# Where VectorE's loop turns, and three smaller edits, in a kernel that runs an ODE beside a mixture of experts

## The chip, the core and the metric

The kernel runs on one core of a Trainium2 chip. The metric is the time in microseconds (us) of one execution on the device. Its engines are named as the profile names them: PE (TensorE), DVE (VectorE), ACT (ScalarE), POOL (GpSimd), SP (SyncE, which here only issues transfers).

## The reference, cut to what matters

The input x has 16 images of 16 x 16 positions with 128 channels. Four residual blocks follow each other, each on a normalized x: an attention with global descriptors, a mixture of 8 experts (the top 2 count), a grouped 3 x 3 convolution, and an ODE solved along each image's positions:

```
t = t + _L0_ffn_ref(_ln_t(t))        # out += (gelu(xt @ W1[e] + b1[e]) @ W2[e] + b2[e]) * scores[:, e]
x = x + _L1_conv_ref(_ln_c(x))       # 3x3, 8 groups
t = t + _L1_ffn_ref(_ln_t(t))        # the ODE:
    f = lambda z: tanh(tanh(z @ W1.T + b1) @ W2.T + b2) @ W3.T + b3
    k1 = f(y); k2 = f(y + dt/2 k1); k3 = f(y + dt/2 k2); k4 = f(y + dt k3)
    y = y + dt (k1 + 2 k2 + 2 k3 + k4) / 6        # 255 steps, one after the other
```

The ODE starts from each image's first position alone. So once that position's values are known the 255 steps can run from there, and the experts, the statistics of the next normalization and the convolution are needed only for the output.

## The kernel before, in words

After a prologue (loading, attention, normalization, gating) every engine runs its own part of one long chain of 255 steps. A step has four stages (j = 0 to 3), and a stage has two layers, HA and HB, so a step has 8 layers. **A layer** goes round three engines: PE multiplies (L614 with the low halves of the fp16 weights, L620 with the high ones) into two banks; DVE adds the halves up in each bank (`tensor_reduce`, L1224); ACT takes tanh twice (L926 to fp16, L927 to fp32); DVE forms the low half of the result (L1234); PE starts the next layer as soon as the first L926 is there. The constants of the ODE are added by small products with an identity (`inject`, L605).

The rest of the work is put beside the steps. **A round** is two steps, so 16 layers; the gap ahead of each layer is a **place**, numbered 0 to 15 from the round's start, and a function `beside(slot)` says what each engine does there. In the expert rounds there are 64 rounds, one for each pair of a tile of 512 tokens and an expert; PE's 24 wide products of 512 columns (L669) are spread over places 1 to 15 by the table `PER_SLOT`; place 0 has none. ACT does the gelu at places 2 to 9 (L899), POOL forms the low halves (L383) and adds the result to x (L388). DVE does the rest: it copies the next expert's first bias at place 12 (B1E, L1170), takes the finished result out of PE's bank in four pieces of 128 columns at places 1 to 4 of the next round (L1178), and copies the next second bias at place 7 of the next round (B2E, L1182). SP fetches the next scores when all pieces are out.

After the expert rounds comes one step alone, then 8 rounds of statistics, 16 rounds of convolution, 4 steps with part of the output, and 73 plain steps. In those last stages PE fills places with a wide product whose result nobody reads (`keep_clock`, L676).

Each engine runs its queue in the order in which it is written; the engines meet at semaphores. Each stage is a loop on every engine (`Fori`), whose body is one round (the first of the 64 expert rounds stands ahead of the loop): 62 times the expert loop branches back at the end of place 15, behind the last DVE instruction of the second step (L1265). Statistics branches back 7 times and convolution 15 times. In the plain steps the body is one step. What a wait compares with is worked out in registers by the engine's own queue; where it hangs on the loop's counter that is a row called REGISTER_ALU, or ISA where several of them are fused.

## Time and profile before

| what | us |
|---|---|
| median of three runs | 2964.03 (2962.12 to 2967.22) |
| the profiled execution's own time | 2960.89 |
| its span, first to last instruction | 2959.0 |
| busy: PE, DVE, ACT, POOL | 2844.7, 2364.2, 1411.4, 590.9 |
| prologue, up to the first expert round | 189.85 |
| 64 expert rounds | 1403.74 |
| the step alone | 11.01 |
| statistics (8 rounds) | 178.47 |
| convolution (16 rounds) | 344.79 |
| the 4 steps with output | 42.80 |
| 72 of the 73 plain steps | 768.74 |

The stages are stretches of the trace between starts of ACT's first tanh. Busy times of PE overlap its own pipeline, so 96% of the span says only that PE seldom stands still. In the timeline rows below each row gives start, duration, engine, line and operation; a row that merges several instructions of one line has their count behind an x, and brackets give the idle time ahead of it and what ended it.

### The profile page before, as it was taken

To read this page: it belongs to the slowest core of one execution; us is meant where nothing else is said; L and a number is where in the kernel's file an instruction comes from. 1 tells how busy PE (TensorE), PEld (TensorE's weight loads), DVE (VectorE), ACT (ScalarE), POOL (GpSimd) and SP (SyncE) were. 2 spreads that over 40 slices of the span, in tenths; PEclk is the share of its full clock that TensorE was granted. 3 is DMA by queue.
4 is the path that set the end of the run, shared out by engine and by line. 5 is a ranking of instruction groups with operands and counts; after the bars stand their busy time and mean duration, and the time that the engine had idled before them with its cause. 6 is when DMAs were issued, how large, how long until landed. Compare 5 with 4: busy or idle time off the path is not lost.

```text
span 2959.0 us, 197476 instructions
## 1 busy us (share of the span) xinstructions
PE 2844.7 (96%) x76930; PEld 2323.3 (79%) x76930; DVE 2364.2 (80%) x12900; ACT 1411.4 (48%) x8958; POOL 590.9 (20%) x903
## 2 busy tenths in 40 slices
PE   7789999999999999999999999999999999999998
PEld 3478888888888888888888887888888888888887
DVE  4668888888888888888888887888888888888887
ACT  5455555555555555555554444444333333333333
POOL 5023233232332332323322001111100000000000
PEclk9779999999999999999999999999999999999999
DMA  3000000000000000000000000000000000000000
GB/s 115 0 11 12 11 14 11 11 14 11 12 13 11 14 11 11 14 11 13 12 11 9 0 0 1 0 0 0 4 11 0 0 0 0 0 0 0 0 0 14
DMA packets 21975, 28.13 MB, mean 10 GB/s; under 512 B 4384, under 2 KB 12896, under 8 KB 21544
## 3 DMA queue, kind: packets, MB, share of 16 engines
q1 hardware_dynamic: 21928, 27.48, 3.0%
q8 instruction: 33, 0.54, 0.1%
q14 instruction: 14, 0.11, 0.0%
HBM read 25.24 MB, written 2.23 MB: 9 GB/s over the span
## 4 chain that ended last, share of the span: by engine, by line
PE 80%; DVE 10%; ACT 5%; issue 3%; SPq 0%; DVEq 0%; DMA 0%; ACTq 0%; POOLq 0%; POOL 0%
PE PSUM L614 29%; PE PSUM L620 25%; PE PSUM L669 12%; PE PSUM L605 5%; DVE PSUM L1224 5%; PE PSUM L676 3%; ACT HA L926 3%; DVE HB L1234 1%; ACT PSUM L927 1%; PE PSUM L706 1%; PE PSUM L641 1%; DVE YB L1212 1%; PE PSUM L452 1%; PE PSUM L645 0%; PE PSUM L484 0%
## 5 line engine op out<-in xcount | busy, mean ns | idle before, releaser
L1224 DVE TENSOR_REDUCE PSUM<-PSUM 128x32 f32<-128x64 f32 x4080 | 866.4, 231 | 179.0 <-PE PSUM L620 150.4
L614 PEld LDWEIGHTS PSUM<-HA,RL 128*128 128x128 f16 x16320 | 554.9, 96 | 322.7 <-ACT HA L926 319.3
L927 ACT ACTIVATE PSUM<-PSUM 128x32 f32<-128x32 f32 x4080 | 788.4, 195 | 0.0
L614 PE MATMUL PSUM<-HA,RL 128*128 128x16 f16 x16320 | 718.2, 170 | 42.7 <-ACT HA L926 18.9
L926 ACT ACTIVATE HA<-PSUM 128x32 f16<-128x32 f32 x2040 | 403.9, 200 | 737.5 <-DVE PSUM L1224 737.4
L926 ACT ACTIVATE HB<-PSUM 128x32 f16<-128x32 f32 x2040 | 403.6, 199 | 712.4 <-DVE PSUM L1224 712.3
L614 PE MATMUL PSUM<-HB,RLU 128*128 128x16 f16 x16320 | 717.4, 170 | 5.0
L620 PE MATMUL PSUM<-HA,RH 128*128 128x32 f16 x16320 | 650.9, 177 | 0.0
L620 PE MATMUL PSUM<-HB,RHU 128*128 128x32 f16 x16320 | 650.1, 177 | 0.0
L614 PEld LDWEIGHTS PSUM<-HB,RLU 128*128 128x128 f16 x16320 | 551.9, 96 | 67.3 <-ACT HB L926 1.8
L620 PEld LDWEIGHTS PSUM<-HA,RH 128*128 128x128 f16 x16320 | 564.0, 96 | 0.0
L620 PEld LDWEIGHTS PSUM<-HB,RHU 128*128 128x128 f16 x16320 | 563.3, 96 | 0.0
L1234 DVE TENSOR_TENSOR HB<-PSUM,HB 128x32 f16<-128x32 f32 x2040 | 388.7, 191 | 169.6 <-ACT PSUM L927 156.5
L1234 DVE TENSOR_TENSOR HA<-PSUM,HA 128x32 f16<-128x32 f32 x2040 | 388.8, 191 | 149.9 <-ACT PSUM L927 119.8
L383 POOL TENSOR_TENSOR G<-G 128x512 f16<-128x512 f32 x256 | 296.3, 1158 | 698.9 <-ACT G L899 698.9
L899 ACT ACTIVATE G<-PSUM,B1E 128x512 f16<-128x512 f32 (+1 forms) x512 | 356.4, 696 | 0.9
L375 POOL TENSOR_TENSOR AI<-VS,AI 128x64 f16<-128x64 f32 x255 | 78.0, 306 | 1183.8 <-DVE VS L1248 1178.2
L676 PE MATMUL PSUM<-CKL,CKH 128*128 128x512 f16 x744 | 281.5, 378 | 0.0
L669 PE MATMUL PSUM<-NHL,W1HL 128*128 (+1 forms) x768 | 257.1, 390 | 0.0
L669 PE MATMUL PSUM<-G,W2HL 128*128 128x512 f16 x768 | 248.3, 377 | 0.0
L605 PE MATMUL PSUM<-CI,IDV 128*128 128x64 f16 x2040 | 225.8, 192 | 10.9
L605 PEld LDWEIGHTS PSUM<-CI,IDU 128*128 128x128 bf16 x1530 | 147.7, 97 | 86.1 <-issue 5.0
(227 smaller groups left out, 3051.2 us busy)
## 6 DMA issues: line engine op xcount, KB each, us to landing
G<-scores SPq DMA_DIRECT2D x64, 256.0 KB, 3.1
N<-in_x SPq DMA_DIRECT2D x8, 256.0 KB, 4.6
NHL<-in_w SPq DMA_DIRECT2D x1, 2048.0 KB, 10.1
STF<-in_w SPq DMA_DIRECT2D x1, 2048.0 KB, 14.7
out<-W2HL SPq DMA_DIRECT2D x8, 256.0 KB, 2.3
G<-in_r SPq DMA_DIRECT2D x1, 1024.0 KB, 5.3
R1K<-in_r SPq DMA_DIRECT2D x1, 256.0 KB, 2.8
R3F<-in_r SPq DMA_DIRECT2D x1, 256.0 KB, 5.5
```

The source lines that it names most:

```text
L375: g.tensor_tensor(AI[:, :, 1], VS[:, :].rearrange("p (m b) -> p m b", m=MC), AI[:, :, 0], ALU.subtract).then_inc(rk_ai, 1)
L383: g.tensor_tensor(GL[:, m], GF[:, m % 2], GH[:, m], ALU.subtract).then_inc(mo_lo, 1)
L605: mm(PP[lay][h][:, 0:W], ident[:, :], what[:, 2 * h:2 * h + 2], start=start, stop=False)
L614: mm(out[m // 2][:, 2 * B * (m % 2):2 * B * (m % 2) + B], lo[:, k, m], src[:, k, 0], start=False, stop=False)
L620: t = mm(out[m // 2][:, bass.ts(m % 2, 2 * B)], hi[:, k, m], src[:, k], start=False, stop=(stop and m % 2 == 1 and k == 3))
L669: t = mm(out[:, :], w, v, start=start, stop=stop)
L676: mm(PS[7][:, :], CKH[:, 0:128], CKL[:, 0:TILE], start=True, stop=True)
L899: A(GF[:, m % 2] if full else GH[:, m], PS[5 + m % 2][:, :], ACT.Gelu, bias=B1E[:, m:m + 1], scale=1.0 / SCALE_M).then_inc(mo_f if full el ...
L926: A(hi[:, 2 * h:2 * h + 2, 0], src, ACT.Tanh, scale=1.0 / scale).then_inc(rk_hi, 1)
L927: A(full, src, ACT.Tanh, scale=1.0 / scale).then_inc(rk_f, 1)
L1224: v.tensor_reduce(bank[:, SUM:SUM + 2 * B].rearrange("p (m b) -> p m b", m=2), bank[:, 0:4 * B].rearrange("p (m c b) -> p m b c", m=2, c=2 ...
L1234: TT(hi[:, sl, 1], full, hi[:, sl, 0], ALU.subtract).then_inc(rk_lo, 1)
```

## The change

Four edits. `rounds` and `part` cut DVE's three loops of rounds so that their bodies run from place 11 of one round to place 10 of the next (`EDGE = 11`); the first 11 places of the first round and the last 5 of the last stand ahead of and behind each loop. PE, ACT and POOL keep their loops. `PIECES` is 3 (176, 168 and 168 columns, at places 1 to 3), the B1E copy moves from place 12 to place 11, the B2E copy from place 7 to place 9. PE gets a wide product in place 0 of each expert round, whose result nobody reads. And the expert's address is asked for once a round (`pe.snap`) rather than at each product.

```
--- before.py
+++ after.py
@@ -63,7 +63,9 @@
 
 ACT_ORDER = {2: (0, False), 3: (0, True), 4: (1, False), 5: (1, True), 6: (2, False), 7: (2, True), 8: (3, False),
              9: (3, True)}
-BIAS_SLOT, ACC_SLOT, PIECES, SCALE_SLOT = 12, SLOTS + 1, 4, SLOTS + 7
+BIAS_SLOT, ACC_SLOT, PIECES, SCALE_SLOT = 11, SLOTS + 1, 3, SLOTS + 9
+PIECE_AT = (0, 176, 344, TILE)
+EDGE = 11
 
 S_TAIL = 1 + SPG * GROUPS
 S_STAT = S_TAIL + 1
@@ -645,9 +647,15 @@
                     t = mm(PK[:, 0:B], RL3[:, k], HSS[:, k, 0], start=False, stop=(k == MC - 1))
                 t.then_inc(rk_k, 1)
 
+            at = [0, 0]
+
             def expert(g, slot):
 
                 first = isinstance(g, int) and g == 0
+                if slot == 0:
+                    mm(PS[6][:, :], CKH[:, 0:128], CKL[:, 0:TILE], start=True, stop=True)
+                    at[0] = (g % NE) * MC if isinstance(g, int) else pe.snap((g % NE) * MC)
+                    at[1] = g // NE if isinstance(g, int) else pe.snap(g // NE)
                 if slot == SLOTS // 2 and not first:
                     pe.wait_ge(mo_y, PIECES * g)
                 for lay, m, k in PE_ORDER[slot] if slot < SLOTS else ():
@@ -655,7 +663,7 @@
                         if k == 0 and m >= 2:
                             pe.wait_ge(mo_f, MC * g + m - 1)
                         w = (W1L if k == 1 else W1H)
-                        v = (NL if k == 2 else NH)[:, bass.ts(g // NE, TILE)]
+                        v = (NL if k == 2 else NH)[:, bass.ts(at[1], TILE)]
                         out, start, stop = PS[5 + m % 2], k == 0, k == 2
                     else:
                         if k == 0:
@@ -665,7 +673,7 @@
                         w = (W2L if k == 1 else W2H)
                         v = (GL if k == 2 else GH)[:, m]
                         out, start, stop = PS[7], m == 0 and k == 0, m == MC - 1 and k == 2
-                    w = w.rearrange("p e m n -> p (e m) n")[:, bass.ds((g % NE) * MC + m, 1)].squeeze(1)
+                    w = w.rearrange("p e m n -> p (e m) n")[:, bass.ds(at[0] + m, 1)].squeeze(1)
                     t = mm(out[:, :], w, v, start=start, stop=stop)
                     if k == 2 and lay == 0:
                         t.then_inc(mo_h, 1)
@@ -1174,7 +1182,7 @@
                         dve.wait_ge(b2e, g + 1)
                         dve.wait_ge(mo_acc, g + 1)
                         dve.wait_ge(sc_in, 16 * g + 16)
-                    c = bass.ts(h, TILE // PIECES)
+                    c = slice(PIECE_AT[h], PIECE_AT[h + 1])
                     STT(TMP[:, c], PS[7][:, c], B2E[:, :], SC[:, c], ALU.add, ALU.mult).then_inc(mo_y, 1)
                 if slot == SCALE_SLOT and not last:
                     dve.wait_ge(mo_y, PIECES * (g + 1))
@@ -1215,9 +1223,11 @@
                 dve.wait_ge(rk_yd, s)
                 TT(YB[:, :], PS[4][:, B:2 * B], YB[:, :], ALU.add).then_inc(rk_y, 1)
 
-            def step(s, first, beside=lambda slot: None, r=0):
+            def step(s, first, beside=lambda slot: None, r=0, layers=range(8)):
                 for j in range(4):
                     for lay, hi in ((0, HA), (1, HB)):
+                        if 2 * j + lay not in layers:
+                            continue
                         for h in range(2):
                             bank = PSUM[:, 2 * lay + h]
                             dve.wait_ge(rk_p, count(s, j, lay, h))
@@ -1268,16 +1278,31 @@
                         beside(8 * r + 2 * j + lay)
 
             step(0, True)
-            moe_round(step, expert, -1, late=False)
-            with dve.Fori(0, GROUPS - 1) as i:
-                moe_round(step, expert, i)
+
+            def part(s, beside, begin, end):
+                for r in range(2):
+                    inside_step = range(max(begin - 8 * r, 0), min(end - 8 * r, 8))
+                    if len(inside_step):
+                        step(s + r, False, beside, r, inside_step)
+
+            def rounds(start, count, beside):
+                part(start, beside(0, True), 0, EDGE)
+                with dve.Fori(0, count - 1) as i:
+                    part(start + 2 * i, beside(i, False), EDGE, SLOTS)
+                    part(start + 2 * (i + 1), beside(i + 1, False), 0, EDGE)
+                part(start + 2 * (count - 1), beside(count - 1, False), EDGE, SLOTS)
+
+            def experts_beside(g, opening):
+                def beside(slot):
+                    if slot < EDGE and not opening:
+                        expert(g - 1, slot + SLOTS)
+                    expert(g, slot)
+                return beside
+
+            rounds(1, GROUPS, experts_beside)
             moe_tail(step, expert)
-            with dve.Fori(0, NT) as t:
-                for r in range(2):
-                    step(S_STAT + 2 * t + r, False, lambda slot, t=t: statistics(t, slot), r)
-            with dve.Fori(0, B) as t:
-                for r in range(2):
-                    step(S_CONV + 2 * t + r, False, lambda slot, t=t: conv(t, slot), r)
+            rounds(S_STAT, NT, lambda t, opening: lambda slot: statistics(t, slot))
+            rounds(S_CONV, B, lambda t, opening: lambda slot: conv(t, slot))
             with dve.Fori(S_OUT, STEPS) as s:
                 step(s, False)
             dve.wait_ge(rk_s, 4 * STEPS)
```

What this does to the order of instructions, first on DVE. The expert loop's end before (place 14's last instruction to the branch; the loop's head, place 0's reduce, follows the branch):

```order
L1252 SCALAR_TENSOR_TENSOR UT<-PSUM,UT 128x4x16
L1223 REGISTER_ALU
L1224 TENSOR_REDUCE PSUM<-PSUM 128x32
L1234 TENSOR_TENSOR HB<-PSUM,HB 128x2x16 x2
L1263 REGISTER_ALU
L1264 TENSOR_TENSOR HSS<-PSUM,FS 128x4x16
L1265 TENSOR_TENSOR PSUM<-PSUM,FS 128x64
L1272 REGISTER_ALU
L1272 COMPARE_AND_BRANCH
```

And the expert loop's end now (place 9 to the branch behind place 10; the head is place 11's reduce):

```order
L1268 COPY FS<-PSUM 128x64
L1188 REGISTER_ALU
L1190 REGISTER_ALU
L1190 COPY B2E<-B 128x1
L1233 REGISTER_ALU
L1234 TENSOR_REDUCE PSUM<-PSUM 128x32
L1244 TENSOR_TENSOR HA<-PSUM,HA 128x2x16 x2
L1253 REGISTER_ALU
L1254 SCALAR_TENSOR_TENSOR VS<-PSUM,VS 128x64
L1290 REGISTER_ALU
L1290 COMPARE_AND_BRANCH
```

The branch left the end of the round, where two instructions stand behind the pair on HB, for a place with one instruction behind the pair on HA; the B2E copy came to place 9.

On DVE, place 4 and the start of place 5 before, with the fourth piece (L1178):

```order
L1234 TENSOR_TENSOR HA<-PSUM,HA 128x2x16 x2
L1246 REGISTER_ALU
L1247 SCALAR_TENSOR_TENSOR AI<-PSUM,VS 128x4x16
L1248 SCALAR_TENSOR_TENSOR VS<-PSUM,VS 128x64
L1178 SCALAR_TENSOR_TENSOR G<-PSUM,B2E,G 128x128
L1223 REGISTER_ALU
L1224 TENSOR_REDUCE PSUM<-PSUM 128x32
```

And now, from the third piece at place 3 on:

```order
L1186 SCALAR_TENSOR_TENSOR G<-PSUM,B2E,G 128x168
L1233 REGISTER_ALU
L1234 TENSOR_REDUCE PSUM<-PSUM 128x32
L1244 TENSOR_TENSOR HA<-PSUM,HA 128x2x16 x2
L1256 REGISTER_ALU
L1257 SCALAR_TENSOR_TENSOR AI<-PSUM,VS 128x4x16
L1258 SCALAR_TENSOR_TENSOR VS<-PSUM,VS 128x64
```

Place 4 has no piece any more, and the one ahead of it is 40 columns wider.

On PE, the head of the expert loop before, places 0 and 1:

```order
L743 ISA
L605 MATMUL PSUM<-CI,IDV 128x64 x2
L624 ISA
L614 MATMUL PSUM<-HA,RL 128x16 x8
L626 REGISTER_ALU
L614 MATMUL PSUM<-HA,RL 128x16 x5
L620 MATMUL PSUM<-HA,RH 128x32 x12
L669 ISA x2
L669 MATMUL PSUM<-NHL,W1HL 128x512
L669 ISA
```

And now:

```order
L751 ISA
L607 MATMUL PSUM<-CI,IDV 128x64 x2
L656 MATMUL PSUM<-CKL,CKH 128x512
L626 ISA
L616 MATMUL PSUM<-HA,RL 128x16 x8
L628 REGISTER_ALU
L616 MATMUL PSUM<-HA,RL 128x16 x5
L622 MATMUL PSUM<-HA,RH 128x32 x12
L677 ISA x2
L677 MATMUL PSUM<-NHL,W1HL 128x512
L677 ISA
```

The wide product came to place 0; the register rows ahead of the first expert products at place 1 stand where they stood, with the same count.

## Rows read from the trace of the kernel before

**Rows 1.** Chain of waits, 1000 to 1024 us (expert rounds): shares by line

```profile
by line: PE PSUM L614 29.5%; PE PSUM L620 26.1%; PE PSUM L669 21.7%; PE PSUM L605 5.3%; DVE PSUM L1224 4.0%; issue 3.4%; DVE HB L1234 2.0%; ACT HA L926 1.7%; ACT PSUM L927 1.7%; DVE PSUM L1265 1.4%; DVEq L1272 1.3%; PE PSUM L641 0.8%; DVE H
```

**Rows 2.** ACT's timeline, the same round: first tanh of places 15, 0, 4, 5, 7, 8

```profile
1000.03 0.20 ACT L926 ACTIVATE HB<-PSUM 128x32 f16<-128x32 f32 x1 [0.92 <-DVE PSUM L1224]
...
1001.50 0.20 ACT L926 ACTIVATE HA<-PSUM 128x32 f16<-128x32 f32 x1 [0.98 <-DVE PSUM L1224]
...
1006.94 0.20 ACT L926 ACTIVATE HA<-PSUM 128x32 f16<-128x32 f32 x1 [0.27 <-DVE PSUM L1224]
...
1008.34 0.20 ACT L926 ACTIVATE HB<-PSUM 128x32 f16<-128x32 f32 x1 [0.34 <-DVE PSUM L1224]
...
1011.01 0.20 ACT L926 ACTIVATE HB<-PSUM 128x32 f16<-128x32 f32 x1 [0.28 <-DVE PSUM L1224]
...
1012.42 0.20 ACT L926 ACTIVATE HA<-PSUM 128x32 f16<-128x32 f32 x1 [0.35 <-DVE PSUM L1224]
```

**Rows 3.** DVE's timeline, the same round: places 15, 0, 2, 4, 7 and 10

```profile
1000.79 0.22 DVE L1265 TENSOR_TENSOR PSUM<-PSUM,FS 128x64 f32<-128x64 f32 x1
1001.23 0.36 DVE L1224 TENSOR_REDUCE PSUM<-PSUM 128x32 f32<-128x64 f32 x2 [0.22 <-PE PSUM L620]
...
1005.03 0.34 DVE L1178 SCALAR_TENSOR_TENSOR G<-PSUM,B2E,G 128x128 f32<-128x128 f32 x1
1005.34 0.43 DVE L1224 TENSOR_REDUCE PSUM<-PSUM 128x32 f32<-128x64 f32 x2
...
1007.83 0.34 DVE L1178 SCALAR_TENSOR_TENSOR G<-PSUM,B2E,G 128x128 f32<-128x128 f32 x1
1008.09 0.36 DVE L1224 TENSOR_REDUCE PSUM<-PSUM 128x32 f32<-128x64 f32 x2
...
1012.02 0.15 DVE L1182 COPY B2E<-B 128x1 f32 x1
...
1015.74 0.21 DVE L1244 SCALAR_TENSOR_TENSOR VS<-PSUM,VS 128x64 f32<-128x64 f32 x1
1016.18 0.43 DVE L1224 TENSOR_REDUCE PSUM<-PSUM 128x32 f32<-128x64 f32 x2 [0.23 <-PE PSUM L620]
```

**Rows 4.** PE's timeline, the same round: place 0

```profile
1001.34 0.23 PE L605 MATMUL PSUM<-CI,IDV 128*128 128x64 f16 x2
1001.75 0.41 PE L614 MATMUL PSUM<-HA,RL 128*128 128x16 f16 x10 [0.18 <-ACT HA L926]
```

**Rows 5.** DVE's timeline, a plain step: its loop's end and head

```profile
2223.69 0.22 DVE L1265 TENSOR_TENSOR PSUM<-PSUM,FS 128x64 f32<-128x64 f32 x1
2224.00 0.23 DVE L1224 TENSOR_REDUCE PSUM<-PSUM 128x32 f32<-128x64 f32 x1
```

**Rows 6.** PE's timeline, the same plain step's head

```profile
2224.21 0.23 PE L605 MATMUL PSUM<-CI,IDV 128*128 128x64 f16 x2
...
2224.52 0.43 PE L614 MATMUL PSUM<-HA,RL 128*128 128x16 f16 x11
```

**Rows 7.** DVE's timeline, a convolution round: its loop's end and head

```profile
2084.49 0.22 DVE L1265 TENSOR_TENSOR PSUM<-PSUM,FS 128x64 f32<-128x64 f32 x1
2084.95 0.36 DVE L1224 TENSOR_REDUCE PSUM<-PSUM 128x32 f32<-128x64 f32 x2 [0.24 <-PE PSUM L620]
```

**Rows 8.** Stretches (start:end, length, busy of five engines, granted clock, DMA share, GB/s)

```profile
256.25:279.07 22.82, 22.53 (x600) 18.11 (x600) 18.20 (x103) 12.46 (x72) 6.88 (x9) 0.93 0.03 11
258.00:260.00 2.00, 2.00 (x41) 1.48 (x40) 1.22 (x6) 0.49 (x5) 0.00 (x0) 0.50 0.00 0
1505.57:1528.37 22.80, 22.52 (x600) 18.11 (x600) 18.20 (x103) 12.47 (x72) 6.88 (x9) 0.93 0.04 12
1528.37:1550.17 21.80, 21.50 (x600) 17.61 (x600) 18.16 (x103) 12.38 (x72) 6.89 (x9) 1.00 0.05 12
```

**Rows 9.** DMA: queue (packets, MB, share); issue (count, KB, us to landing)

```profile
q8 instruction: 33, 0.54, 0.1%
...
ID<-in_ident SPq DMA_DIRECT2D x1, 64.0 KB, 1.8
```

## The prediction

> **What bounds the kernel now.** I read the chain of waits of one expert round first. Most of it is PE, in small shares on the layers' own lines, but the chain passes through DVE's reduce (L1224) at every layer, and 1.3% of it stands on DVE's queue at L1272, which is the loop itself and no work [rows 1]. So I looked at single layers. ACT's first tanh shows when each layer passes. From place 5 to place 7 two layers take 1011.01 - 1008.34 = 2.67 us, so 1.335 us a layer, which is PE, DVE and ACT one after the other with nothing late [rows 2]. Four intervals of this round are longer: place 15 to 0 takes 1.47, place 4 to 5 takes 1.40, place 7 to 8 takes 1.41 [rows 2], and the fourth (place 1 to 2, on PE) the change does not touch. DVE's rows say why. At place 15 the reduce starts 0.44 us behind L1265, with the loop's branch between them; at place 4 it starts straight behind the fourth piece; at place 7 the B2E copy stands in front of it [rows 3]. A last loss is seen in stretches: a usual round takes 21.80 us at a granted clock of 1.00, but eight rounds of the 64 (the first and the last of them are shown) take about 22.81 at a mean clock of 0.93, and inside such a round there is a stretch at 0.50, which is 1.2 GHz instead of 2.4 [rows 8].
>
> **The loop's branch.** At place 15 the delay is 1.47 - 1.335 = 0.135 us [rows 2]. With the branch moved, place 0's reduce can start on time, so ACT's tanh comes 0.135 earlier, at 1001.365, and PE could start its layer 0.135 before 1001.75, at 1001.615. But PE has a branch of its own there, and its first product (L605) comes only at 1001.34 [rows 4]. In a plain step, where a wide product stands at the same place, the layer starts 2224.52 - 2224.21 = 0.31 us behind L605 [rows 6]. With the new wide product in place 0 the same holds here: the layer starts at 1001.65 at the earliest, not at 1001.615. So 0.10 of the 0.135 is won. The branch is taken 62 times in the expert loop: 62 x 0.10 = 6.2 us. In the convolution the reduce stands 0.46 behind L1265 [rows 7], against 0.31 in a plain step, where the branch costs nothing [rows 5]: 0.15 late, of which PE's branch leaves about 0.12. 15 x 0.12 = 1.8 us. Statistics branches back 7 times; its place 0 already holds a product of 32-bit data that stands behind PE's branch, so PE is the next to be late, and I take nothing of a possible 7 x 0.13 = 0.9.
>
> The branch does not vanish, it now stands between L1244 of place 10 and the reduce of place 11. There the trace has 1016.18 - 1015.74 = 0.44 us [rows 3]: just what the branch took at place 15, and 0.02 less than in the convolution [rows 7]. The 0.44 counts from the start of the last instruction; whether the branch's time really counts from there, or from further up DVE's queue, these rows do not tell, and by the second reading the fit is worse. The bounds are 0 (the reduce cannot start ahead of PE's product, so nothing is won) and 0.13 (as late as now). The nearest row says it fits; I take 0.02 for 62 + 15 + 7 = 84 branches: 1.7 us lost. What is queued behind it is the reduce of place 11, for which ACT and then PE wait.
>
> The Trainium skill, Advanced Engine Details and Errata, section Control Flow Timing, gives about 108 ns for a compare-and-branch. By it the branch would have been hidden at place 15 as well, the moved branch would be worth nothing (no gain of 8.0, no loss of 1.7), and the kernel would come to about 2945. The reduce that starts 0.44 us behind the last instruction in the expert loop, against 0.31 in a plain step [rows 3, 5], says otherwise, so I leave this price out of the sum.
>
> **Pieces and copies.** The fourth piece at place 4 makes the reduce 1.40 - 1.335 = 0.065 late [rows 2]. It goes, in 63 rounds and the single step: 64 x 0.065 = 4.2 us. The columns go to places 1 to 3. A piece of 128 columns holds DVE for 1008.09 - 1007.83 = 0.26 us, and at place 2 there are 1005.34 - 1005.03 = 0.31 [rows 3]. 40 more columns cost between nothing (they fit in the 0.05 that is left) and 40/128 of 0.26, 0.08, which would be 0.03 late. I take 0.01 at each of places 2 and 3: 63 x 2 x 0.01 = 1.3 us lost. The B2E copy leaves place 7, where it makes 1.41 - 1.335 = 0.075 [rows 2]: 63 x 0.075 = 4.7 us. At places 9 and 11, where the copies go, DVE has one instruction of its own behind the pair, as at place 10, where it is idle for 0.23 ahead of the reduce, and a copy lasts 0.15 [rows 3]: nothing. If that cover were gone, the same 0.075 would be paid there. POOL's add and SP's fetch of the scores, which wait for the last piece, can start a place earlier, and PE's wait at place 8 is met sooner; nothing waits for them now, so nothing is won.
>
> **The expert's address.** On PE the rows at place 1 are the same in number and place before and after; the register work was shared between products already. I take 0. One register row more stands at place 8, because 3 x the round is not a number that was there already; it is worth nothing to 0.02 a round, and I take nothing.
>
> **The wide product.** Place 0 is the only place in a round in which PE has nothing wide, and it stands idle for 0.18 us there before the layer [rows 4]. In the slow round that starts at 256.25 the clock is already at 0.50 from 258 to 260, right behind this gap [rows 8]. The plain steps have one wide product in each place and never show it. So I expect the eight drops to go: 8 x (22.81 - 21.80) = 8.1 us. Its cost is in the 0.31 above.
>
> **The sum.** 6.2 + 1.8 + 4.2 + 4.7 + 8.1 = 25.0 won, 1.7 + 1.3 = 3.0 lost: 22.0 us net. The profiled execution took 2960.89 us, so 2938.9. It is 3.1 under the median of 2964.03; from the median the sum gives 2942.0. The runs lie 5 us apart, which would be five drops of the clock; if that is what parts them, the kernel without drops lies by the lower figure. I predict 2940.
>
> **The rivals.** First, the branch is as late at place 11 as it was at place 15. For it: the 0.44 that it needs is all there is. Against it: at place 10 DVE issues one instruction of its own before the branch, at place 15 two. It would cost 84 x 0.13 = 10.9 instead of 1.7, so 2949. Second, the clock still drops, because the product in place 0 is not what was missing. For it: only eight of 64 equal rounds dropped, so the trace does not show the reason directly. Against it: the plain steps. It gives back 8.1: 2948. Both together give 2957.
>
> Third, slower: the moved loops must fetch their code again at the branch. The bodies are as long as before but lie elsewhere, and DVE's code has grown by the peeled parts. The price of a fetch I take from the shortest load shown, 1.8 us from issue to landing [rows 9]. In the convolution loop alone that is 15 x 1.8 = 27, so 2967; in the expert loop 62 x 1.8 = 112, so about 3050. It decides from 25.0/84 = 0.30 us a branch on. Against it: the instruction queue moved 33 packets in the whole execution [rows 9], fewer than the 84 branches of DVE alone, so today's loops of the same length do not fetch. The Trainium skill, Runtime: NRT & Kernel Launch, section Instruction fetch mechanics, says that a taken branch to code outside the small window held on the chip stalls for a fetch; by that rule this rival could be; no row of this trace shows such a stall.
>
> **Chances and range.** The forecast has 0.65, the late branch 0.12, the clock 0.10, both 0.04, the fetch 0.04, and 0.05 is for what I do not see. Without any loss, and with statistics' 0.9, the profile's sum is 2935; with 3 us for the scatter of the runs, 2932 below. Above, the first two rivals (2949, 2948) and the same 3 us: 2952. About 0.2%, 6 us, is what a measurement of this kernel can tell from no change, so faster means under 2958. The forecast, the first two rivals and parts of the rest lie there: 0.91. Within 0.2%: 0.05, half of both rivals together and some of the unseen. Slower: 0.04, the fetch.
>
> **What would show it.** In ACT's first tanhs: place 15 to 0 at 1.37, place 4 to 5 and place 7 to 8 at 1.335, place 10 to 11 at 1.335 to 1.36; a round of about 21.6. In DVE's rows: the reduce of place 11 starts 0.44 to 0.46 behind the last instruction of place 10. In stretches: a clock of 1.00 in every expert round. I am wrong in the branch if place 10 to 11 takes 1.40 or more, in the clock if any round still shows 0.93, and in the pieces if places 2 to 3 or 3 to 4 pass 1.36.

## The result, and the profile after

The changed kernel takes 2952.99 us (median of 6 runs, 2952.21 to 2955.8) against 2963.75 for the kernel before, timed beside it on the same chip: a ratio of 0.9962, 95% interval 0.9952 to 0.9972, so 10.8 us or 0.36% faster. 2940 was forecast, with 2932 to 2952 as the range. The profiled execution took 2953.22 us with a span of 2951.4, where before it was 2960.89 with 2959.0.

The page of the changed kernel: span, busy time by engine, the 40 slices, and the two instruction queues.

```profile
span 2951.4 us, 197650 instructions
...
PE 2847.4 (96%) x76994; PEld 2331.3 (79%) x76994; DVE 2366.2 (80%) x12835; ACT 1417.0 (48%) x8958; POOL 587.9 (20%) x903
...
PEld 3478888888888888888888878888887777777777
DVE  4668888888888888888888878888877777777777
...
PEclk9779999999999999999999999999999999999999
...
q8 instruction: 33, 0.54, 0.1%
q14 instruction: 16, 0.13, 0.0%
```

What to see: the last ten slices, the plain steps, in which the change altered no instruction, stand at 7 for PEld and DVE. The same work in a longer time. The time by stage, read from the starts of VectorE's reduces (steps are counted from 0; the last step is 254), says it in numbers. The columns name the kernels by their runs, which follow below; steps 2 and 3 (21.5 to 21.8 us together) stand in no row.

| stretch, us | before | after | wide_only | edge16 | pad_after | edge10 | best2 |
|---|---|---|---|---|---|---|---|
| start to step 2 | 201.81 | 201.03 | 203.54 | 202.67 | 205.36 | 202.02 | 201.79 |
| steps 4 to 130, expert rounds | 1381.08 | 1364.11 | 1373.68 | 1365.47 | 1362.73 | 1372.36 | 1357.66 |
| 130 to 146, statistics | 173.00 | 174.14 | 173.71 | 174.59 | 173.97 | 173.93 | 173.99 |
| 146 to 178, convolution | 350.26 | 350.17 | 350.52 | 350.48 | 349.11 | 348.59 | 348.61 |
| 178 to 182, output | 42.80 | 43.48 | 42.87 | 43.17 | 42.84 | 42.84 | 42.85 |
| 182 to the last layer, plain | 778.10 | 786.04 | 779.31 | 785.03 | 779.38 | 779.77 | 779.72 |

The expert rounds won 17.0 us. The output and plain steps, whose code the change does not touch, gave 0.7 + 7.9 = 8.6 of it back. Not all of that comes from the change: in wide_only and pad_after the plain steps take 1.2 to 1.3 us more than before with no single place late, some 0.002 us on every layer.

The expert rounds, place by place. A round that answers to [rows 8], and a round of the run that has the wide product alone (stretch, busy of PE, PEld, DVE, ACT, POOL, granted clock, DMA share, GB/s):

```profile
1000.00:1021.65 21.65, 21.52 (x603) 17.74 (x603) 18.22 (x101) 12.46 (x73) 6.83 (x10) 1.00 0.05 12
```
```profile
250.00:271.80 21.80, 21.69 (x603) 17.63 (x601) 18.15 (x104) 12.38 (x72) 6.86 (x10) 1.00 0.04 12
```

Both stand at a granted clock of 1.00, the 2.4 GHz level; before, the round in that place of the span took 22.82 at a mean of 0.93 [rows 8]. None of the 64 rounds is longer than 22.02 us in either kernel. And the two instruction queues moved 33 and 16 packets in the whole execution (33 and 14 before), fewer than the branches of VectorE's cut loops alone: they did not fetch their code again at each branch, so the prediction's third rival did not happen.

VectorE's rows of the changed kernel at place 15 to 0 (what was L1264, L1265, L1224 is now L1274, L1275, L1234) and at place 10 to 11, with the loop's branch now between L1254 and L1234:

```profile
1001.67 0.22 DVE L1274 TENSOR_TENSOR HSS<-PSUM,FS 128x64 f16<-128x64 f32 x1
1001.81 0.22 DVE L1275 TENSOR_TENSOR PSUM<-PSUM,FS 128x64 f32<-128x64 f32 x1
1002.12 0.43 DVE L1234 TENSOR_REDUCE PSUM<-PSUM 128x32 f32<-128x64 f32 x2
...
1005.39 0.39 DVE L1244 TENSOR_TENSOR HA<-PSUM,HA 128x32 f16<-128x32 f32 x2 [0.15 <-ACT PSUM L935]
1005.70 0.21 DVE L1254 SCALAR_TENSOR_TENSOR VS<-PSUM,VS 128x64 f32<-128x64 f32 x1
1006.25 0.36 DVE L1234 TENSOR_REDUCE PSUM<-PSUM 128x32 f32<-128x64 f32 x2 [0.33 <-PE PSUM L622]
```

At place 15 the reduce now follows 0.31 behind L1275 (0.44 in [rows 3]): the whole delay is gone. At place 10 it follows 0.55 behind L1254, where without a branch it was 0.44 [rows 3]: 0.11 late, and that is nearly all of the 0.135 that place 15 lost before.

VectorE's rows of the changed kernel at the end of a plain step, and the first lines of its waits over 2200 to 2860 us (who waited for whom: us, times, longest). The last fence is the same line of the kernel before.

```profile
2218.72 0.21 DVE L1274 TENSOR_TENSOR HSS<-PSUM,FS 128x64 f16<-128x64 f32 x1
2218.85 0.22 DVE L1275 TENSOR_TENSOR PSUM<-PSUM,FS 128x64 f32<-128x64 f32 x1
2219.24 0.36 DVE L1234 TENSOR_REDUCE PSUM<-PSUM 128x32 f32<-128x64 f32 x2 [0.17 <-PE PSUM L622]
```
```profile
DVE PSUM L1234 <- PE PSUM L622: 52.5, 246, 0.2
```
```profile
DVE PSUM L1224 <- PE PSUM L620: 42.4, 186, 0.2
```

0.39 where [rows 5] have 0.31. In the waits it is 60 more of them in a stretch of some 61 steps: one a step, at the loop's end. TensorE is named as the releaser because its semaphore is the last event that the profile has; its products for this layer came no later than before (the last of them starts 0.73 behind the first in both kernels), and what was late was VectorE's own queue.

### The profile page after: what moved, and what is told of

Read it like the earlier page. It is cut to its first block, busy times and chain, and to the rows that moved or that the text cites. A ratio compares the mean times of both kernels' runs of the same rounds, so it can differ in the third digit from the quotient of the medians.

```text
span 2951.4 us, 197650 instructions
## 1 busy us (share of the span) xinstructions
PE 2847.4 (96%) x76994; PEld 2331.3 (79%) x76994; DVE 2366.2 (80%) x12835; ACT 1417.0 (48%) x8958; POOL 587.9 (20%) x903
## 4 chain that ended last, share of the span: by engine, by line
PE 88%; DVE 5%; ACT 4%; issue 2%; DMA 0%; SPq 0%; DVEq 0%; ACTq 0%; POOLq 0%; POOL 0%
PE PSUM L616 32%; PE PSUM L622 28%; PE PSUM L677 12%; PE PSUM L607 6%; PE PSUM L684 4%; DVE PSUM L1234 3%; ACT HA L934 2%; PE PSUM L714 1%; PE PSUM L643 1%; PE PSUM L647 1%; PE PSUM L454 1%; PE PSUM L448 0%; PE PSUM L656 0%; PE PSUM L486 0%; PE PSUM L690 0%
## 5 line engine op out<-in xcount | busy, mean ns | idle before, releaser
L1234 DVE TENSOR_REDUCE PSUM<-PSUM 128x32 f32<-128x64 f32 x4080 | 872.4, 232 | 168.5 <-PE PSUM L622 114.7
L677 PE MATMUL PSUM<-NHL,W1HL 128*128 (+1 forms) x768 | 249.4, 379 | 0.0
L607 PE MATMUL PSUM<-CI,IDV 128*128 128x64 f16 x2040 | 225.3, 191 | 10.4
L607 PEld LDWEIGHTS PSUM<-CI,IDU 128*128 128x128 bf16 x1530 | 146.7, 96 | 83.5 <-issue 1.1
```

The source lines that it names most:

```text
L607: mm(PP[lay][h][:, 0:W], ident[:, :], what[:, 2 * h:2 * h + 2], start=start, stop=False)
L677: t = mm(out[:, :], w, v, start=start, stop=stop)
L1234: v.tensor_reduce(bank[:, SUM:SUM + 2 * B].rearrange("p (m b) -> p m b", m=2), bank[:, 0:4 * B].rearrange("p (m c b) -> p m b c", m=2, c=2 ...
```

## The experiments

The theories after the result. A: what a backward branch of VectorE costs hangs on where its loop lies in VectorE's instruction stream, so peeled code in one stage changes the price in another. B: the plain steps are longer for another reason (TensorE's stream, the clock). C: the rotation itself makes branches dearer. For the moved branch, D: its time counts from the last instruction that waits for a semaphore; E, the prediction's reading: from the start of the last instruction. Positions are the number of the loop's first instruction in VectorE's stream as built; each empty instruction holds two waits for what has already come (so 404 waits in the edit are 202 instructions). VectorE's queue steps and branches are rows of the trace too, though the timelines here leave them out; where the text gives the start of a branch (COMPARE_BRANCH) or of a register step, it is read from them.

**Position.** The kernel before, with 202 empty instructions:

```diff
+            for _ in range(404):
+                dve.wait_ge(consts, 1)
             dve.wait_ge(w_in, 16 * len(SMALL))
             layer_norm(0)
```

> The kernel before, with 202 instructions that do nothing (two waits each that hold already) put into VectorE's idle 12.9 us ahead of its first layer norm, so that the loop over the plain steps begins at the same place of VectorE's instruction stream as in the changed kernel (instruction 1072 for 870). Theory A (what a backward branch of VectorE costs hangs on where its loop lies in the stream): the step's last layer goes from 1.335 to about 1.42 us in the 77 output and plain steps with nothing else changed there, +6.5 us; the expert loop's branch shifts too, by an unknown amount of up to 0.1 x 62; in all about 2970 and at least 2968. Rival B (the lengthening comes from something else of the change, TensorE's stream or the clock): the layers stay at 1.335, and the time at 2964.

Measured: 2997.79 us, ratio 1.0113 (1.0096 to 1.013). Its plain steps' last layer takes 1.415 us for 1.334 before; the other seven stand at 1.337, the third at 1.345, for 1.334 to 1.335. VectorE's rows there (two lines further down in this kernel, L1266, L1267, L1226):

```profile
2284.94 0.21 DVE L1266 TENSOR_TENSOR HSS<-PSUM,FS 128x64 f16<-128x64 f32 x1
2285.07 0.22 DVE L1267 TENSOR_TENSOR PSUM<-PSUM,FS 128x64 f32<-128x64 f32 x1
2285.46 0.23 DVE L1226 TENSOR_REDUCE PSUM<-PSUM 128x32 f32<-128x64 f32 x1 [0.17 <-PE PSUM L620]
```

The same 0.39 with no line of the change in it: A, and not B or C. The queue rows show where the time goes: from the branch's start to the next pass's first register step 0.28 us pass here and in the changed kernel, 0.20 in the kernel before. The size of the total was missed, and the stages say why: 10.8 us at the start (an empty instruction takes 20.6 us/202 = 0.10 us, so they did not fit into the idle time), 7.5 in the plain steps, 0.7 in the output steps, and 16.5 in the expert rounds, where the loop at position 553 has its reduce 0.53 instead of 0.45 behind L1267, place 15's layer takes 1.564 instead of 1.469, and 18 rounds behind the first instead of 8 are longer than 22.3 us. So where place 15 is later the clock also drops more often (15 such rounds in pad74 below, where it takes 1.58).

The changed kernel with 54 of them:

> The changed kernel, with 54 such empty instructions ahead of VectorE's first layer norm, so that the plain loop begins 256 instructions behind where it began in the kernel before (1126 for 870). Theory A, if the position counts modulo a block of 256 instructions or a divisor of it: the plain steps' last layer is back at 1.335 us, 6.5 us less, 2946 to 2947, and the expert loop's branch (pitch 0.55 us at instruction 319, now 373) may move by up to 0.1 x 62 either way. Theory A without such a period: the layer stays at 1.42, or comes out anywhere from 1.335 to 1.45. Rival B: nothing moves, 2953.

Measured: 2944.52 us, ratio to before 0.9931 (0.9914 to 0.9947). The plain steps' last layer is back at 1.337 and the stretch from step 182 on at 779.38. The rows at a plain step's end (0.20 from the branch to the first register step again):

```profile
2240.93 0.21 DVE L1276 TENSOR_TENSOR HSS<-PSUM,FS 128x64 f16<-128x64 f32 x1
2241.06 0.22 DVE L1277 TENSOR_TENSOR PSUM<-PSUM,FS 128x64 f32<-128x64 f32 x1
2241.37 0.23 DVE L1236 TENSOR_REDUCE PSUM<-PSUM 128x32 f32<-128x64 f32 x1
```

So the loss that the position brought to the plain and output steps, 6.7 + 0.6 us in the two traces, can be had back by empty code alone; the two medians lie 8.5 us apart. The expert loop's branch did not move with the position here (0.54 at 373, 0.55 at 319).

Four more positions, of the kernel before with as many empty instructions as the names say (single executions of 2987.01, 2976.19, 2974.05 and 2962.92 us; only the layers are read):

> The kernel before with 74 empty instructions: the plain loop begins at 944, which is 128 ahead of where it was dear (1072). If the position counts modulo 256 instructions: the plain steps' last layer at 1.335 us. If it counts modulo 128, 64, 32 or 16: 1.415. The expert loop begins at 425: pitch 0.44 us by the first.

> The kernel before with 170 empty instructions: the plain loop is 1040 to 1113. The runs so far let a block's border lie at about 1070 to 1076. If any loop that lies over a border is dear: the plain steps' last layer at 1.415 us. If only a loop whose head stands within a few instructions ahead of a border is dear: 1.335, since the border is some 30 instructions behind this head. The expert loop begins at 521, 40 ahead of a border: 1.47 at place 15 by the second, 1.56 by the first.

> The kernel before with 208 empty instructions: the plain loop is 1078 to 1151, just behind the border that the runs so far put at 1070 to 1076. If a head just ahead of a border is what is dear: the plain steps' last layer at 1.335 us, and the expert loop (559, a border at 558 to 564) at 1.56 at place 15 if its head is still ahead of it, 1.47 if not. If a whole range of positions is dear and the border is only where it begins: 1.415.

> The kernel before with 128 empty instructions: the plain loop begins at 998, 128 from the two places where it was cheap (870 and 1126). So far it was cheap at 870, 1123 and 1126 and dear at 944, 1040, 1070, 1072 and 1078, which fits borders every 128 instructions (a loop of 74 is cheap where it lies between two) and also some rule with a period of 256. Borders every 128: the plain steps' last layer at 1.335 us. A period of 256 only: 1.41 to 1.44.

| plain loop begins at | 870 | 944 | 998 | 1040 | 1070 | 1072 | 1078 | 1123 | 1126 |
|---|---|---|---|---|---|---|---|---|---|
| run | before | pad74 | pad128 | pad170 | edge16 | after, pad_before | pad208 | edge10 | pad_after |
| last layer, us | 1.335 | 1.436 | 1.337 | 1.417 | 1.415 | 1.417, 1.415 | 1.415 | 1.340 | 1.337 |

The first three of these runs ruled guesses out: a single border every 256 instructions (944 would be cheap), and a price only for a head just ahead of a border (1040 and 1078 would be cheap). What is left was put to the test by pad128 and held: 998 is as cheap as 870 and 1126, 128 to either side. All nine fit one rule, borders every 128 instructions, of which one lies between 54 and 89 past a multiple of 128 in this count: the loop of 74 instructions is cheap where it lies between two borders and pays 0.08 to 0.10 us a pass where it crosses one.

Three more readings of the same traces bear the rule out. The first time that the plain loop is passed through, VectorE stands still once for 0.26 to 0.27 us more than in later passes: at the second reduce of the third layer in the changed kernel, pad_before and pad74, 22 instructions behind the head, and at the first reduce of the sixth layer in pad170, 54 behind it. In stream positions that is 1094, 1094, 966 and 1094, each 70 past a multiple of 128. (In edge16 and pad208 no such stop is seen.) In the changed kernel:

```profile
2113.72 0.23 DVE L1234 TENSOR_REDUCE PSUM<-PSUM 128x32 f32<-128x64 f32 x1 [0.23 <-PE PSUM L622]
2114.19 0.23 DVE L1234 TENSOR_REDUCE PSUM<-PSUM 128x32 f32<-128x64 f32 x1 [0.25 <-PE PSUM L622]
```

Second, a loop of 47 instructions in the prologue (L1038 before): in the five kernels where it lies across such a place (before, wide_only, edge16 and after, with its head at row 34 of the stream, and pad128, at 162) 0.28 to 0.34 us pass from its branch to the next register step, in the other nine (heads at 88, 108, 204, 236 and 242) 0.20 to 0.21. Third, the loops of 149 to 157 instructions always cross a border, and have 0.27 to 0.33 in every kernel.

The expert loop's pitch (from L1265 to the reduce) is 0.45 and 0.42 at 351 and 479, 0.55 and 0.53 at 425 and 553, and 0.42 at 521 and 559, so at pad170 and pad208 place 15 takes 1.446 and 1.437, less than either theory in their expectations allowed. What is dear at 425 and 553 lies ahead of the branch: the register step before it starts 0.18 to 0.19 behind what was L1264, against 0.06 at the other four positions, and from the branch on there is 0.27 to 0.30 at all six. That step is 155 instructions behind the head, at 580 and 708, 68 past a multiple of 128, so it is the end of the loop that meets the border there. That at the other positions the border falls where the queue waits anyway fits the rule, but no run tests it. What the border is made of stays open.

The Trainium skill, Runtime: NRT & Kernel Launch, section Instruction fetch mechanics, has code held in two blocks of 16 KiB (256 instructions each) and a stall where a branch leaves that window. By it a loop of 74 instructions would pay nothing anywhere. The runs show a period of 128, and 0.08 to 0.10 us a pass for crossing, far below the 1.8 us of the shortest load in [rows 9]; the measurement decides.

**Parts of the change.** The wide product alone, in the kernel before:

```diff
+                if slot == 0:
+                    mm(PS[6][:, :], CKH[:, 0:128], CKL[:, 0:TILE], start=True, stop=True)
```

> The kernel before with the unused wide product in place 0 alone. If the eight drops of the clock are held off by this product alone: all expert rounds at 21.8 us and none at 22.82, 8 x 1.03 = 8.2 us less, about 2955.5. If they were held off by the earlier branch of VectorE: the eight rounds stay at 22.82 and the time at 2963 to 2964. If the product is not free behind the late reduce of place 0: up to 0.1 x 62 = 6 us more than either.

Measured: 2957.13 us, ratio 0.9976 (0.9966 to 0.9985). No pair of steps is above 22.02 us, the usual one takes 21.80 (21.79 before), place 15 is at 1.470 as before. So the product alone keeps the clock up, at no cost; the first reading holds.

All but the rotation, with the loops beginning at place 0:

```diff
-EDGE = 11
+EDGE = 16
```

> The changed kernel with VectorE's loops beginning at place 0 again (a whole first round peeled); its expert loop begins at instruction 351, as in the kernel before, its plain loop at 1070, two ahead of the changed kernel's. Theory A: the expert branch has its old pitch of 0.44 us at place 15, 0.10 to 0.135 late, so place 15's layer is back at 1.44 to 1.47 and place 10's at 1.335: 62 x (0.12 - 0.105) = about 1 us more in the expert rounds; the plain steps stay at 1.42; in all 2953 to 2955. Rival C (the rotation itself makes VectorE's branches dearer): the plain steps are back at 1.335, 2946 to 2948.

Measured: 2955.1 us, ratio 0.9966 (0.9953 to 0.9978). Place 15 is at 1.469, place 10 at 1.337, the plain steps' last layer at 1.415: A as it was put, and C falls. Against the run wide_only it isolates pieces and copies: place 4 from 1.413 to 1.337, place 7 from 1.405 to 1.336, while place 5, which had caught up a little behind the fourth piece, goes from 1.325 to 1.337. Against the changed kernel it isolates the rotation: place 15 from 1.469 to 1.338, place 10 from 1.337 to 1.445.

**Where the branch's time counts from.** Mean layers of the expert rounds, us, by the place that the layer begins with (from rows given to 0.01 us, so good to some 0.004):

| place | before | after | edge16 | edge10 | best1 | best3 |
|---|---|---|---|---|---|---|
| 0 | 1.336 | 1.340 | 1.337 | 1.339 | 1.339 | 1.599 |
| 1 | 1.507 | 1.432 | 1.435 | 1.432 | 1.433 | 1.336 |
| 9 | 1.349 | 1.350 | 1.353 | 1.587 | 1.348 | 1.349 |
| 10 | 1.335 | 1.445 | 1.337 | 1.338 | 1.337 | 1.338 |
| 15 | 1.469 | 1.338 | 1.469 | 1.337 | 1.336 | 1.337 |
| a usual round | 21.79 | 21.65 | 21.67 | 21.78 | 21.55 | 21.71 |

The changed kernel, padded, with the branch behind place 9:

```diff
-EDGE = 11
+EDGE = 10
```

> The changed kernel with the loops beginning at place 10 in place of 11 (54 empty instructions as in the padded one; plain loop at 1123). At place 9 VectorE's last operation, a copy of FS, waits for nothing, at place 10 it waits for a semaphore. Theory D (the branch's 0.55 us count from the last instruction that waits): the branch hides behind place 9, place 9's layer is 1.34 to 1.36 and place 10's 1.335 for 1.43, 62 x 0.09 = 5.6 us less in the expert rounds and 30 x 0.06 in the two stages behind, about 2937 to 2938. Theory E (they count from the start of the last operation, which stands at the same 0.31 us behind the state update at either place): place 9 takes the 1.43 to 1.45 over, and the time stays at 2944 to 2945.

Measured: 2953.14 us, ratio 0.9958 (0.9942 to 0.9975). The total fits neither theory, the stages do. Place 9 to 10 in the convolution, and below it in an expert round:

```profile
1895.64 0.39 DVE L1246 TENSOR_TENSOR HB<-PSUM,HB 128x32 f16<-128x32 f32 x2 [0.15 <-ACT PSUM L935]
1895.95 0.21 DVE L1270 COPY FS<-PSUM 128x64 f32<-128x64 f32 x1
1896.40 0.43 DVE L1236 TENSOR_REDUCE PSUM<-PSUM 128x32 f32<-128x64 f32 x2 [0.23 <-PE PSUM L622]
```
```profile
1010.10 0.21 DVE L1270 COPY FS<-PSUM 128x64 f32<-128x64 f32 x1
1010.26 0.15 DVE L1192 COPY B2E<-B 128x1 f32 x1
1010.80 0.36 DVE L1236 TENSOR_REDUCE PSUM<-PSUM 128x32 f32<-128x64 f32 x2 [0.39 <-PE PSUM L622]
```

In the convolution the branch stands there and costs nothing: 0.45 behind L1270, as TensorE allows, and the layer takes 1.338 where place 10 took 1.419 in the changed kernel. The copy of FS starts 0.31 behind the state update, as L1254 does at place 10, so E would have it late; it waits for nothing, so D has VectorE's queue past it and at the branch already. The queue rows say the same: here the branch starts at 1895.93, 0.02 ahead of the copy; at place 10 of the changed kernel it starts 0.09 behind L1254, which waits. From there to the next register step it is 0.31 and 0.33. In the expert rounds the B2E copy, which the change had put in place 9, stands behind two waits right ahead of the branch, and the reduce is 0.54 behind it; the branch starts only 0.09 behind that copy. That price was not foreseen in the expectation. Nor was statistics': there a register step for a sum (L1200) stands ahead of the branch at place 9, which takes 1.409 where it took 1.338 in the changed kernel. So the copy was moved behind the branch:

```diff
-                if slot == SCALE_SLOT and not last:
-                    dve.wait_ge(mo_y, PIECES * (g + 1))
-                    dve.wait_ge(mo_x, g + 1)
-                    v.tensor_copy(B2E[:, :], B2[:, bass.ds((g + 1) % NE, 1)]).then_inc(b2e, 1)
+                if slot == EDGE:
+                    v.tensor_copy(B2E[:, :], B2[:, bass.ds(g % NE, 1)]).then_inc(b2e, 1)
```

> The kernel of the run edge10 with the B2E copy moved from place 9 (ahead of the branch, behind two waits) to place 10 (behind it, no wait of its own). Theory D (the 0.55 us of the branch count from the last instruction that waits, and the copy's two waits stood there): place 9's layer falls from 1.587 to 1.34 to 1.36, place 10 stays at 1.34; the round 21.55 for 21.79, 62 x 0.24 = 15 us less, about 2938. Theory E: place 9 at 1.43 to 1.45, round 21.64, 2944.

Measured: 2940.09 us, ratio 0.9916 (0.99 to 0.9933), place 9 at 1.348, the round at 21.55: D. Its rows at place 9 to 10, with the branch between the last two:

```profile
1003.19 0.39 DVE L1244 TENSOR_TENSOR HB<-PSUM,HB 128x32 f16<-128x32 f32 x2 [0.15 <-ACT PSUM L935]
1003.50 0.21 DVE L1268 COPY FS<-PSUM 128x64 f32<-128x64 f32 x1
1003.95 0.23 DVE L1234 TENSOR_REDUCE PSUM<-PSUM 128x32 f32<-128x64 f32 x1 [0.24 <-PE PSUM L622]
```

The kernel before fits as well. At place 15 the last instruction that waits is L1264, and the row below stands 0.13 ahead of the L1265 of [rows 3]; from it to the reduce at 1001.23 are 0.57 us, against 0.55 from L1254 at place 10 in the changed kernel. Where no branch stands between them, either has its reduce 0.44 to 0.45 behind it.

```profile
1000.66 0.21 DVE L1264 TENSOR_TENSOR HSS<-PSUM,FS 128x64 f16<-128x64 f32 x1
```

**Two trials at place 1**, which took 1.43 us in every kernel above, with the change and without (the mean of 1.507 before holds the rounds in which the clock dropped). First the wait for the scores, moved to the B2E copy:

```diff
                 if slot == EDGE:
+                    dve.wait_ge(sc_in, 16 * g + 16)
...
                         dve.wait_ge(mo_acc, g + 1)
-                        dve.wait_ge(sc_in, 16 * g + 16)
```

> As the run before it, and the wait for the loaded scores moved from the first result piece (place 1, behind two other waits) to the B2E copy at place 10. Place 1's layer has stood at 1.43 in every kernel so far. If that is because VectorE's queue works through three waits and two address steps between the copy of FS and the reduce: 1.36 to 1.39, 62 x 0.04 to 0.07 = 2.5 to 4.5 us less than the run before it. If something else (TensorE's product, the piece's own time) sets it: 1.43 again and the same time.

Measured: 2939.04 us, ratio 0.9915 (0.9898 to 0.9931). Place 1 is still at 1.432, so VectorE's waits do not set it. The two medians are 1.05 us apart and the ranges overlap; the expert rounds are alike (1357.53 and 1357.66).

Then the first expert product, moved to place 0 for the unused one:

```diff
-PER_SLOT = (0, 2, 2, 1, 2, 1, 2, 1, 2, 2, 2, 1, 2, 1, 2, 1)
+PER_SLOT = (1, 1, 2, 1, 2, 1, 2, 1, 2, 2, 2, 1, 2, 1, 2, 1)
...
-                    mm(PS[6][:, :], CKH[:, 0:128], CKL[:, 0:TILE], start=True, stop=True)
```

> The run best2 with the first expert product moved from place 1 to place 0, where it stands in for the unused wide product, which is taken out. Place 1's layer has been 1.43 us in every kernel, with two products of 0.30 us each and two corner products ahead of TensorE's next 13. If TensorE's queue sets that place: 1.34, 62 x 0.09 = 5.6 us less, 2933 to 2934, and with a product of the same width at place 0 the clock does not drop there either. If VectorE sets it: 1.43 and 2939. If a real product at place 0 stops the clock from being held: some rounds 1.0 us longer.

Measured: 2949.47 us, ratio 0.9947 (0.9931 to 0.9964). Place 1 falls to 1.336, so TensorE set it, but place 0 takes 1.599. TensorE at place 0, in the run best2 (L656 is the unused product) and in this one (L676 the real one):

```profile
1010.30 0.23 PE L607 MATMUL PSUM<-CI,IDV 128*128 128x64 f16 x2
1010.37 0.38 PE L656 MATMUL PSUM<-CKL,CKH 128*128 128x512 f16 x1
1010.58 0.48 PE L616 MATMUL PSUM<-HA,RL 128*128 128x16 f16 x13
```
```profile
1018.09 0.23 PE L607 MATMUL PSUM<-CI,IDV 128*128 128x64 f16 x2
1018.43 0.39 PE L676 MATMUL PSUM<-NHL,W1HL 128*128 x1
1018.66 0.47 PE L616 MATMUL PSUM<-HA,RL 128*128 128x16 f16 x13
```

The product starts 0.07 behind L607 in one and 0.34 in the other. With the round's first expert product go the register steps that work out its two addresses, two rows of TensorE's queue of 0.15 and 0.06 us; they stand directly ahead of it, now between L607 and the layer. The clock held here too: the longest pair of steps took 21.80. Whether at place 1 the addresses or the second product cost the 0.09 was not separated, since this run moved both.

## Why the prediction missed, step by step

Forecast and measurement of each term of the sum, in us (+ is won). The measured terms are sums over all rounds of a stage:

| term | forecast | measured | read from |
|---|---|---|---|
| branch gone from place 15, expert rounds | +6.2 | +8.3 | edge16 to after, place 15 |
| branch at place 11, expert rounds | 62 x 0.02 = -1.2 | -6.7 | edge16 to after, place 10 |
| branch gone, convolution | +1.8 | +2.2 | before to after, place 15 |
| branch at place 11, the two stages behind | 22 x 0.02 = -0.4 | -1.3 - 0.5 = -1.8 | before to after, place 10 |
| statistics, the rest | 0 | +0.9 - 0.8 = +0.1 | before to after, places 15 and 0 |
| fourth piece gone | +4.2 | +4.9 - 0.8 = +4.1 | wide_only to edge16, places 4 and 5 |
| wider pieces at places 2 and 3 | -1.3 | 0 | after: 1.338, 1.338 |
| B2E copy gone from place 7 | +4.7 | +4.4 | wide_only to edge16, place 7 |
| the clock's drops | +8.1 | +8.0 | before to wide_only, expert rounds |
| the address | 0 | 0 (place 1 at 1.43 throughout) | all |
| output and plain steps | no term | -0.7 - 7.9 = -8.6 | before to after |

The measured terms sum to 10.0; the medians are 10.8 apart, the spans 7.6.

Two steps failed. The first is the term of the moved branch. The prediction took 0.44 from the start of the last instruction as the branch's time, and therefore 0.02 late at place 11; it had written down that the time might count "from further up DVE's queue", and that is how it is. Counted from the last instruction that waits, place 10 has no more to spare than place 15, and each branch cost 0.108 in the expert rounds, near the upper bound of 0.13. It is 8.5 us for 1.7 over the three stages, and the first rival, which had 0.12, is what happened there. The prediction's test for itself, place 10 to 11 at 1.40 or more, came out against it. (Its 84 branches are 82, as the cut loops of the two stages behind branch back once less each; that is 0.04 us.)

The second is a term that was not there. The prediction summed the stages that the change edits and let the plain steps stand, where [rows 5] show the branch at no cost. Their loop is the same code, but it moved by 202 instructions because of the parts peeled off the loops ahead of it, and with that it came to lie over a border. Of the 8.6 us, 7.3 are gone again in pad_after and so belong to the position (6.1 of them are the last layer); the other 1.3 are the 0.002 us on every layer that kernels without this loss show too, and their cause stays open. The third rival had the right place to look, moved code, but it priced a whole fetch at 1.8 us or nothing and asked only about the rotated loops. With these two terms the sum is 22.0 - (8.5 - 1.7) - 8.6 = 6.6, and terms on the winning side that were put too low, place 15 and the wider pieces above all, make up the rest.

What held: the place 15 delay goes, more fully than forecast, because the layer at place 0 starts 0.28 behind L607 and not the 0.31 of [rows 6] (1.338 for 1.37); pieces and copies; the clock, for the reason given, shown by the product alone.

Two of the experiments' kernels beat both: the changed kernel with 54 empty instructions (2944.52), and with the branch behind place 9 and the B2E copy behind the branch (2940.09, and 2939.04 with a wait moved), 0.85% under the kernel before. These two mend the steps that failed. That they end within 1 us of the 2940 that was forecast is partly chance, since the terms that were won were larger than forecast.

## What to carry to other kernels

When a change adds or removes instructions ahead of a tight loop on the same engine, that loop is part of the change: read the pitch over its back edge again, and try a few positions with empty instructions, since here 7 us hung on where 74 untouched instructions lay. Put a back edge where the last instruction ahead of it waits for nothing, and keep instructions with waits or register steps behind the branch, not ahead of it. To price a branch, count from the last waiting instruction to the first one of the next pass, and compare it with the same distance at the place it is to be moved to.

## What the runs showed of the hardware that I had not expected

- VectorE's price for a backward branch depends on the loop's position with a period of 128 instructions: 1.335 to 1.340 us against 1.415 to 1.436 for the same layer at nine positions. From the branch to the next register step it is 0.20 to 0.21 us in loops that lie between two borders (the plain loop of 74 and the prologue's of 47) and 0.27 to 0.34 in all others, over fourteen kernels; the first pass over a border at 70 past a multiple of 128 shows as a stop of 0.26 to 0.27 us in four of them.
- From the last waiting instruction over the branch to the reduce behind it VectorE takes 0.54 to 0.58 us in the expert loop (0.68 and 0.70 in pad_before and pad74, where the border lies just ahead of the branch), and in the expert rounds and the convolution none of it is seen where that last wait is the state update's own, whose second half starts 0.55 to 0.56 us ahead of the reduce.
- An instruction of VectorE with two waits for something long done still takes 0.10 us of its queue (202 of them 20.6 us).
- In the expert rounds behind the first, TensorE's granted clock fell only in kernels whose rounds start with no wide product: eight rounds over 22.3 us before, 18 in pad_before, where place 15's layer took 0.095 longer, none in the kernels with one wide product at place 0, whether its result was used or not. (The first round is longer before, 22.72, because the prologue's lower level of 1.2 GHz lasts into it.)
